# A macaron attention layer: values weighed at the end of a slot, a bank of scores beside the staging products, merged score runs, reordered loads and projections

## What was changed

PE now issues a slot in this order: the products with E together with the slot's first bank of scores, on opposite halves of the rows; exponents 0, 1 with scores 1, 2; exponents 2 alone; exponents 3 with scores 3; and then the weighing of the slot before, which stood ahead of exponents 3. Runs of score tiles that lie an equal step apart become one matmul with a two-step access pattern. The rows of the maxima are sent ahead of the next load of the bias's first half in the DMA queue's order, and the outputs are copied one slot later. Ahead of slot 0 the second batch's projections are cut into pieces among the banks of scores, the preparation of E on VectorE moves behind the first two layer norms and the first residual, and the first feed-forward block gives PE ten hidden units of 16 instead of nine.

```diff
-PE_UNITS = (9, 10, 3, 9)
+PE_UNITS = (10, 10, 3, 9)
 ACT_UNITS = 4
...
-        return (3, 0, 1, 2)
+        return (2, 0, 1, 3)
...
+def steps_of(runs):
+
+    out, left = [], list(runs)
+    while left:
+        place, kt, count, v = left.pop(0)
+        for other in left:
+            step = other[1] - kt + QT * (other[3] - v)
+            if other[2] == count and step > 0:
+                left.remove(other)
+                out.append(((place, other[0]), kt, v, count, step))
+                break
+        else:
+            out.append(((place,), kt, v, count, 0))
+    return out
+
+
+def two_of(block, step):
+
+    return bass.AP(block.tensor, block.offset, [list(block.ap[0]), [step, 2], list(block.ap[1])])
...
                 if v % 2 == 0 and 4 <= v + 2 < UNITS:
                     load_k((v + 2) // 2, 1)
+                if 1 <= v and v + 4 < UNITS:
+                    load_q(v + 4)
                 if 1 <= v and v + 2 < UNITS:
                     load_skewed(v + 2, 1)
-                if 1 <= v and v + 4 < UNITS:
-                    load_q(v + 4)
                 if v + 3 < UNITS:
                     store_qe(v + 3, 1)
                     store_qe(v + 3, 2)
                 if v % 2 == 1 and v + 3 < UNITS:
                     load_k((v + 3) // 2, 0)
+                if v + 1 < UNITS:
+                    max_rows(v + 1)
                 if v + 3 < UNITS:
                     load_skewed(v + 3, 0)
                     store_qe(v + 3, 3)
-                if v + 1 < UNITS:
-                    max_rows(v + 1)
                 if v + 4 < UNITS:
                     store_qe(v + 4, 0)
...
             for quarter in range(4):
                 fix(1, quarter)
-            rests_of_parts()
             for quarter in range(4):
                 keep_last(2, quarter)
             max_rests(0)
+            rests_of_parts()
...
+                if n > QT and n % QT == 1:
+                    copy_out(n // QT - 1)
...
+                if n == -S_LEAD + 2:
+                    scale_q(1)
                 if n == -S_LEAD + 3:
-                    scale_q(1)
+                    shift_k(1)
                 if n == -S_LEAD + 4:
-                    shift_k(1)
                     cut(0)
-                if n == -2:
+                if n == -1:
...
-                if n >= QT and n % QT == 0:
-                    copy_out(n // QT - 1)
...
-            moments(0, x_in[0])
-            moments(1, x_in[1])
+            layer_norm(0, x_in[0])
+            layer_norm(1, x_in[1])
+            xn_t_copy(1)
+            dve.wait_ge(channels_loaded, 16)
+            hidden_sum(0)
+            g_total(0)
+            residual(0, x1_of[0])
+            layer_norm(2, x1_of[0])
             dve.wait_ge(e_loaded, 48)
...
+            xn_t_copy(2)
...
-            normalised(0, x_in[0])
-            normalised(1, x_in[1])
-            xn_t_copy(1)
-            dve.wait_ge(channels_loaded, 16)
-            hidden_sum(0)
-            g_total(0)
-            residual(0, x1_of[0])
-            layer_norm(2, x1_of[0])
-            xn_t_copy(2)
...
+            def second_batch(n, t):
+
+                piece = 4 * (n + S_LEAD) + t
+                if piece in (5, 7):
+                    project_q(1, [(piece - 5) // 2])
+                if piece in (9, 11):
+                    project_k(1, [(piece - 9) // 2])
+                if 13 <= piece < 17:
+                    project_v(1, range(2 * (piece - 13), 2 * (piece - 13) + 2))
...
-            def qe(j):
+            def qe_products(j):
+
                 entry = T_AT["qe", j]
                 u, s, g = j // QT, j // QT % QSETS, j % 2
                 quarter, h, qt = qe_tile(j % QT)
@@ -1208,8 +1243,12 @@
                     pe.wait_ge(q_loaded[s], 16 * Q_LOADS * (u // QSETS + 1))
                 wait_bank(pe, entry)
                 for i in range(2):
-                    last = pe.matmul(ps[:, entry[1], QEW * i:QEW * i + QEW], q_set[rows, s, h, P * (qt + i):P * (qt + i) + P],
-                                     e_rows[rows, :], start=True, stop=True)
+                    yield pe.matmul(ps[:, entry[1], QEW * i:QEW * i + QEW], q_set[rows, s, h, P * (qt + i):P * (qt + i) + P],
+                                    e_rows[rows, :], start=True, stop=True)
+
+            def qe(j):
+                for mm in qe_products(j):
+                    last = mm
                 last.then_inc(t_filled, 1)
 
             def scores(sc, t, g):
@@ -1219,13 +1258,15 @@
                 s, ks = u % QSETS, u // 2 % KSETS
                 h, qt, tiles = score_tile(sc, t)
                 rows = slice(HB * g, HB * g + KS)
-                runs = runs_of(tiles, qt)
                 if sc % (2 * QT) == 0 and t == 0:
                     pe.wait_ge(k_loaded[ks], 16 * K_LOADS * (u // 2 // KSETS + 1))
                 wait_bank(pe, entry)
-                for place, kt, count, variant in runs:
-                    yield pe.matmul(ps[:, entry[1], P * place:P * (place + count)], q_set[rows, s, h, P * qt:P * qt + P],
-                                    k_set[rows, ks, variant, P * kt:P * (kt + count)], start=True, stop=True)
+                for places, kt, variant, count, step in steps_of(runs_of(tiles, qt)):
+                    out = ps[:, entry[1], P * places[0]:P * (places[0] + count)]
+                    keys = k_set[rows, ks, variant, P * kt:P * (kt + count)]
+                    if step:
+                        out, keys = two_of(out, P * (places[1] - places[0])), two_of(keys, P * step)
+                    yield pe.matmul(out, q_set[rows, s, h, P * qt:P * qt + P], keys, start=True, stop=True)
...
-            def together(n, t):
-
-                turned = exponents(n, t) if 0 <= n < SLOTS else iter(())
-                scored = scores(n + S_LEAD, t, 1 - t % 2) if 0 <= n + S_LEAD < SLOTS else iter(())
+            def together(turned, scored):
+
...
             def slot(n):
-                if Q_FIRST <= n + Q_LEAD < SLOTS:
-                    qe(n + Q_LEAD)
+                def scored(t, g):
+                    return scores(n + S_LEAD, t, g) if 0 <= n + S_LEAD < SLOTS else iter(())
+
+                def turned(t):
+                    return exponents(n, t) if 0 <= n < SLOTS else iter(())
+
+
+                together(qe_products(n + Q_LEAD) if Q_FIRST <= n + Q_LEAD < SLOTS else iter(()), scored(0, n % 2))
                 if n == AT_SLOT:
...
                 for t in range(4):
                     if t == 3:
-                        if 1 <= n <= SLOTS:
-                            weigh(n - 1)
                         if (n + M_LEAD) % QT == 0 and 0 <= n + M_LEAD < SLOTS:
                             max_to_rows((n + M_LEAD) // QT)
                         if n % QT == 1 and n > QT:
@@ -1344,15 +1387,13 @@
                             entry = S_AT["proj", c]
                             wait_bank(pe, entry)
                             project_out(c, entry[1], s_filled)
-                    together(n, t)
+
+                    together(turned(t), scored((1, 2, None, 3)[t], 1 - t % 2) if t != 2 else iter(()))
+                    second_batch(n, t)
+                if 1 <= n <= SLOTS:
+                    weigh(n - 1)
                 if n == -S_LEAD:
                     transposes(3)
-                if n == -S_LEAD + 2:
-                    project_q(1)
-                if n == -S_LEAD + 3:
-                    project_k(1)
-                if n == -S_LEAD + 4:
-                    project_v(1)
                 if n == -1:
                     pe.wait_ge(q_scaled, 4)
                     pe.wait_ge(k_shifted, 4)
```

More of the change, by code:

```diff
@@ L41 @@
 KM = KS + 3
-PE_UNITS = (9, 10, 3, 9)
+PE_UNITS = (10, 10, 3, 9)
 ACT_UNITS = 4
 OWN_UNITS = tuple(INNER - n - ACT_UNITS for n in PE_UNITS)
-ACT_ORDER = ((0, 9, 1, 2, 10, 3, 4, 11, 5, 6, 12, 7, 8),
+ACT_ORDER = ((0, 10, 1, 2, 11, 3, 4, 12, 5, 6, 13, 7, 8, 9),
              (0, 10, 1, 2, 11, 3, 4, 12, 5, 6, 13, 7, 8, 9),
@@ L49 @@
              (0, 9, 1, 2, 10, 3, 4, 11, 5, 6, 12, 7, 8))
-DVE_ORDER = ((13, 9, 14, 10, 11, 15, 12),
+DVE_ORDER = ((14, 10, 11, 15, 12, 13),
              (14, 10, 11, 15, 12, 13),
@@ L519, in _ @@
                 store_qe(2, quarter)
+            max_rows(0)
             sp.wait_ge(x_new, 4)
             load_skewed(2, 0)
-            max_rows(0)
             for i in range(3):
@@ L585, in _ @@
             rstd_of(0)
-            rstd_of(1)
             pool.wait_ge(channels_loaded, 16)
@@ L589, in _ @@
             for j in range(max(PE_UNITS)):
+                if j == 3:
+                    rstd_of(1)
                 pool.tensor_scalar(w2_diag[:, j, :], ident[:], w2_c[:, j:j + 1], None, ALU.mult).then_inc(diag_ready, 1)
@@ L661, in _ @@
                 keep_last(0, quarter)
-            rstd_of(3)
-            for quarter in range(4):
-                keep_last(1, quarter)
             pool.wait_ge(q_stored, PARTS_STORED)
@@ L669, in _ @@
             clear_rest(0, 1)
+            rstd_of(3)
+            for quarter in range(4):
```

(26 more changed lines are left out.)

## The program it belongs to

```python
H, G, MAX_POS = 16, 4, 128            # hd = 8, four query heads share a key head
q, k, v = x @ Wq.T, x @ Wk.T, x @ Wv.T
scores = einsum('bhqd,bhkd->bhqk', q * hd ** -0.5, k)
dist = clip(pos[None, :] - pos[:, None], -127, 127) + 127
scores = scores + einsum('bhqd,kqd->bhqk', q * hd ** -0.5, E[dist])   # relative positions
out = softmax(scores) @ v
def ffn(x):
    s = x @ Win + bin_                                     # 64 bottleneck channels
    g = einsum('btmh,mh->btm', relu(s[..., None] * W1 + b1), W2) + b2   # 16 hidden units for each
    return g @ Wout + bout
x = x + 0.5 * ffn(layernorm(x))
x = x + attention(layernorm(x)) @ Wo.T
x = x + 0.5 * ffn(layernorm(x))
```

## The kernel as it stood

| | |
|---|---|
| time, median of 3 runs | 540.33 us (537.08 to 540.33) |
| profiled execution | 537.84 us, span 535.7 us |
| PE busy | 464.6 us, 87% |
| VectorE (DVE) busy | 436.7 us, 82% |
| ScalarE (ACT) busy | 389.4 us, 73% |
| GpSimd (POOL) busy | 209.5 us, 39% |
| chain that ended last, by engine | PE 52%, DVE 20%, DMA 18%, issue 4%, ACT 3% |
| chain, costliest lines | weighing L1268 15%, DMA of the maxima 13%, transposed bias L1245 9% |

### One profiled run, no edit

How to read it: one execution, slowest core, us unless ns; L and a number is a source line. 1 busy time by engine, 2 the same in 40 slices (tenths; PEclk the granted TensorE clock), 3 DMA queues, 4 the chain that set the end, 5 groups by cost and what they waited for, 6 DMA issues and landing times.

```text
span 535.7 us, 13239 instructions
## 1 busy us (share of the span) xinstructions
PE 464.6 (87%) x4878; PEld 244.0 (46%) x4878; DVE 436.7 (82%) x1126; ACT 389.4 (73%) x730; POOL 209.5 (39%) x435
## 2 busy tenths in 40 slices
PE   0788538899999998999899999999989999999566
PEld 0333213345554554545455454555545555443433
DVE  5776646898898988989899898989988899866574
ACT  0584332467898988989899998989988777888034
POOL 6810056865523644343445435244543430210030
PEclk9999555758999999999999999999999999999768
DMA  4004899799968877796879789688885620000011
GB/s 124 1 0 143 227 322 343 257 304 283 319 203 267 256 247 224 236 295 214 275 239 286 223 241 322 198 270 260 256 233 196 201 78 3 5 2 1 0 39 40
DMA packets 82282, 102.19 MB, mean 191 GB/s; under 512 B 4890, under 2 KB 78330, under 8 KB 82218
## 3 DMA queue, kind: packets, MB, share of 16 engines
q1 hardware_dynamic: 81426, 100.86, 60.5%
q10 hardware_dynamic: 792, 0.50, 0.4%
HBM read 61.52 MB, written 39.44 MB: 188 GB/s over the span
## 4 chain that ended last, share of the span: by engine, by line
PE 52%; DVE 20%; DMA 18%; issue 4%; ACT 3%; SPq 1%; POOL 1%; DVEq 0%; ACTq 0%
PE ps L1268 15%; DMA q<-max_row 13%; PE ps L1245 9%; PE ps L1254 8%; PE ps L1227 7%; DVE far_max L1033 6%; DMA qe_dram<-qe_stage 4%; DVE score_copy L1030 3%; PE ps L1151 3%; DVE bias L938 2%; PE ps L1211 2%; PE ps L1285 2%; PE ps L1127 2%; DVE bias L923 1%; PE ps L1296 1%
## 5 line engine op out<-in xcount | busy, mean ns | idle before, releaser
L812 ACT ACTIVATE probs<-ps 128x512 f32<-128x512 f32 x512 | 278.7, 614 | 48.9 <-PE ps L1254 48.6
L1227 PE MATMUL ps<-k,q 48*128 48x256 bf16 (+3 forms) x928 | 191.0, 297 | 8.8 <-DVE near_max L1030 8.0
L1030 DVE CUSTOM_DVE_ANT_0 score_copy<-ps,bias 128x512 bf16<-128x512 f32 x256 | 165.9, 684 | 27.8 <-PE ps L1227 18.5
L1033 DVE TENSOR_REDUCE far_max<-ps 128x1 f32<-128x512 f32 x256 | 174.6, 686 | 16.9 <-PE ps L1227 14.1
L1245 PEld LDWEIGHTS ps<-ident,bias 64*128 64x128 f32 x1408 | 125.1, 139 | 118.0 <-ACT probs L812 91.1
L1254 PE MATMUL ps<-q,k 51*128 51x384 bf16 (+3 forms) x896 | 174.2, 288 | 0.0
L1245 PE MATMUL ps<-ident,bias 64*128 64x64 f32 x1408 | 162.0, 233 | 12.0 <-DMA q<-max_row 10.5
L1268 PE MATMUL ps<-probs,v_all 128*32 128x512 f32 x1024 | 138.1, 612 | 1.7 <-ACT probs L812 1.6
L805 ACT COPY qe_stage<-ps 128x512 f32<-128x512 f32 x128 | 73.9, 584 | 44.2 <-PE ps L1211 28.3
L622 POOL TENSOR_SCALAR_AFFINE_SELECT bias<-bias 128x384 f32<-128x384 f32 (+1 forms) x64 | 37.0, 578 | 134.4 <-DMA bias<-qe_dram 134.3
L1227 PEld LDWEIGHTS ps<-k,q 48*128 48x128 bf16 x928 | 73.8, 96 | 23.1 <-DVE near_max L1030 13.1
(11 more groups left out here) (102 smaller groups left out, 365.6 us busy)
## 6 DMA issues: line engine op xcount, KB each, us to landing
bias<-qe_dram SPq DMA_DIRECT2D x64, 768.0 KB, 6.8
qe_dram<-qe_stage SPq DMA_DIRECT2D x64, 512.0 KB, 7.9
q<-q_rows SPq DMA_DIRECT2D x32, 192.0 KB, 7.3
k<-k_rows SPq DMA_DIRECT2D x32, 102.0 KB
bias<-in_x SPq DMA_DIRECT2D x2, 512.0 KB, 5.8
out<-bias SPq DMA_DIRECT2D x4, 256.0 KB, 2.5
q_rows<-bias SPq DMA_DIRECT2D x1, 768.0 KB, 3.6
q_rows<-late_rows SPq DMA_DIRECT2D x1, 768.0 KB, 4.7
```

What stands on the lines that cost most here:

```text
L812: act.activation(probs[:, 4 * (n % 2) + t, :], ps[:, from_bank, :], ACT.Exp).then_inc(t_freed, 1)
L1030: dve.tensor_tensor_reduce(score_copy[:, t, :], ps[:, from_bank, :], bias[:, s, h, qt, :], 1.0, -3.0e38, ALU.add, ALU.max, near_max[:, par ...
L1033: dve.tensor_reduce(far_max[:, par, tile:tile + 1], ps[:, from_bank, :], AX_X, ALU.max).then_inc(s_freed, 1)
L1227: yield pe.matmul(ps[:, entry[1], P * place:P * (place + count)], q_set[rows, s, h, P * qt:P * qt + P], k_set[rows, ks, variant, P * kt:P ...
```

## Timing with the edit

New time over old: 1.054, so slower.

The changed kernel took 569.51 us (median of 4 runs, 567.84 to 572.52) against 540.33 us in the same comparison: 1.054 times the time before, with an interval of 1.045 to 1.063. It is slower; 519 us had been forecast.

A forecast was written before the change was run, and what follows sets the result against it. The prediction took PE to set the pace, busy 51.16 of 55 us in the slots. From 540 us it took 16 for border waits, 3 for E's preparation and 2 for projections: 519 us, range 507 to 532.

The forecast's parts named there:

- no longer queues behind the bias's load: At unit borders, the DMAs of the maxima, 5.64 and 6.33 us, avoid the bias load, helping PE's wait vanish.
- a forecast of -21 us: Whole kernel: 16 us at the borders, 3 us from E's preparation and 2 us from projections, from 540 to 519 us.
- The wait of PE's first exponents for the DMA of the maxima: At unit borders: about 1.05 us each, expected to vanish at about 15 borders, 16 us.
- the 1.05 us that had been forecast: At each unit border: the part of about 1.65 us lost that was put down to PE's wait for the maxima's DMA.
- The forecast's own way to a slower kernel: In the slots: ScalarE empties its banks, then waits for staging products; 28 us, about 547 us; chance of slower 0.06.
- The 5 us ahead of the slots: Ahead of slot 0: 3 us from moving E's preparation into idle time, perhaps 2 us from projections in pieces.

The follow-up runs named there:

- the repaired kernels: The changed kernel with the rows of the maxima behind the first-half load again (534.0 us), both queue places as before (531.7 us), or GpSimd splitting maxima first (531.14 us).

## Review

### Why the prediction was wrong

**The main cause.** In the DMA queue's program the rows of the maxima were put ahead of the next first-half load of the bias. The queue then waits for the maxima with that load behind them, the traffic bunches at the start of a unit, the second-half load lands over 10 us after its issue, and GpSimd, whose program corrects that half ahead of splitting the next maxima, splits them at 238.30 us where VectorE had them at 234.72. PE runs dry for over 3 us in every second unit and then works some 6 us at half clock. With the rows of the maxima put back alone, the changed kernel took 534.0 us instead of 569.5; with the late loads kept and only GpSimd's order turned round it took 531.1 us, 0.987 times the kernel before (0.979 to 0.995). Either link broken, the loss is gone. Six stalls stand in the chain of the changed kernel, each behind a load of 10.1 to 11.8 us, and a pair of units with one is 6.2 us longer than without: 37 us, an estimate, against the 37.8 us between the changed kernel and the one with the queue's order put back whole (531.7 us).

The DMA queue's order is the cause, and GpSimd's the road that the delay took. With the rows of the maxima left in their new place and only the second-half load put back ahead of the queries' load, the kernel took 562.96 us: PE's wait for the split maxima fell from 27.2 to 4.8 us, and it waited 9.5 us for late queries instead.

**The step that failed.** The prediction said of the maxima's DMA that it "no longer queues behind the bias's load" and counted that as pure gain. It did not ask what now queues behind the maxima, though the diff showed it: a queue that issues in order and waits for the maxima holds up everything behind. Nor did it follow GpSimd, which is busy 39% of the span; an engine that is mostly idle still hands on a delay if its program puts a late job ahead of an urgent one. This is the step that turned a forecast of -21 us into +29 us.

The Trainium skill, in "DMA: Bandwidth & Descriptors", section "Two DMAs through the same engine are not ordered", says that descriptors within one queue of one DMA engine start in order. No run here shows the start of single descriptors. What the trace shows is that in the changed kernel the second-half load, issued at 223.50 us behind a first-half load, two stores, keys and queries, needed 10.50 us, where the median of these loads is 7.0 us.

**What was right, and what only looked so.** The wait of PE's first exponents for the DMA of the maxima did go, as predicted: 10.5 us in 10 waits before, 0.9 us in 2 with the rows of the maxima and the queries' load both back in their old places in the queue, between 110 and 470 us. The prediction credited the queue's new order with a share of it; that run shows that the changes on PE suffice. And the gain of a unit, 0.87 us (23.41 to 22.54), lies near the 1.05 us that had been forecast, but that is luck, for it came from another place. The forecast took 1.05 us off the border of two units and nothing off the slots. In fact the border went from 1.65 to 2.06 us, though the wait for the DMA was gone, and the slots gave 1.28 us a unit (eight slots of 2.56 us instead of 2.72). At the border PE now waits for GpSimd's split of the maxima, 7.2 us in 14 waits against 1.1 us in 2 before; that is half a microsecond each, and the rest of the border's growth was not taken apart. Which of the changes on PE shortens the slot, the merged score runs, the scores beside the staging products or the place of the weighing, no run separates.

**The forecast's own way to a slower kernel** was that the weighing at the end of a slot would empty ScalarE's banks, at 0.22 us a slot or 28 us. It did not: with the loads in their old order ScalarE's waits for exponents fell from 47.0 us to 12.5 us between 110 and 470 us; those for staging products rose from 3.9 us to 17.4 us, besides 8.4 us at one copy, which is less in all, and the kernel took 531.7 us. The time came out slower by another way than the one that had been priced.

**The 5 us ahead of the slots** did not last. In the changed kernel VectorE began the first residual 3.0 us earlier (31.87 us instead of 34.88), and the scores' maxima 2.1 us earlier (77.72 instead of 79.81). With the queue's order put back, the first unit's maxima were sent at 106.62 us, 4.3 us earlier than the 110.89 before, but the second unit's at 135.63 us, against 134.97: nothing was left. That kernel has a stall of 7.39 us in its first unit, until a staging copy of ScalarE at 133.45 us. The DMA queue waits at the same time, 6.8 us until 133.44 us, for a store of staging products to land; the copy's program waits for such a store too, so this is its likely holder, but it was not tried. The stall is one reason why the repaired kernels gain 5 to 8 us, and not the 10.2 us that the units from the second to the fourteenth give (283.5 to 273.3 us).

**The clock.** In the changed kernel the granted clock goes from 1.00 to 0.50 (the 1.2 GHz level) behind the stall, and behind each of the six stalls a weighing takes 1.86 us instead of 1.00. The prediction had no term for it. The Trainium skill, in "TensorE: Matmul & The Clock Gate", section "HAM oscillation — how this bites in real kernels", tells of a kernel in which each wait for a DMA throttles PE, so that the next stretch of work starts at the low clock. The trace agrees, though PE's wait here is for the split maxima: the clock is 0.50 from 239 to 245 us, and its mean is 0.94 from 155 to 375 us, where it was 1.00 before.

### What to carry to other kernels

When a transfer is moved up in an in-order queue, list what now stands behind it and what it waits for: here a small urgent transfer that waits late in a unit blocked the large loads that could have gone early. Then follow the delayed data to the engine that uses it, and look at what that engine's program has next; here four short operations of GpSimd that PE needed stood behind corrections of the bias that could come later without a cost that shows. Last, when a forecast gain appears, check that it came from the place that was forecast. Price the order of the lightly loaded engines and queues as carefully as that of the bound one, above all when the bound one gets faster and leaves them less time.

### What had not been expected of the hardware

A stall that shows as about 4 us of waiting costs more than that: in the changed kernel PE stood idle from 236 to 239 us, and the clock was at half from 239 to 245 us. A pair of units with one stall took 51.29 us (maxima sent at 214.15 and 265.44 us). With the queue's order put back two units took 45.09 us (204.69 to 249.78 us), 6.2 us less, of which the waiting explains about 4.
